# Attention weights packed on the host instead of transposed by DMA on the chip

### What is the reference?

```python
def proj(W):                                   # W is (out, in): 2048 x 1024
    y = jnp.einsum('bnd,ed->bne', X, W)
    return y.reshape(B, N, H, 2 * dh).transpose(0, 2, 1, 3)
Q = proj(Wq); K = proj(Wk); V = proj(Wv)       # dh = 128, 256 columns a head
A1 = Q1 @ K1 * scaling; A2 = Q2 @ K2 * scaling # halves of each head
attn = softmax(A1) - lam * softmax(A2)
O = rms_norm(attn @ V)
out = jnp.einsum('bne,de->bnd', O, Wo)         # Wo is (1024, 2048)
x = x + layernorm(out)                         # X above is layernorm(x)
x = x + layernorm(moe(layernorm(x)))
```

### Which lines change?

Wq, Wk, Wv and Wo are laid out on the host as (head, 128, 2048), each head's block in the very order of its SBUF tile. A load is still eight slices of 128 x 1024 float32 through two staging buffers and eight casts on VectorE, but a cast writes straight into s_wqT, s_wkT, s_wvT or s_woTh. The 64 transposes of a load, the buffers s_wsb and the semaphores ds_wt are gone. TensorE waits for the casts of its head in place of the transposes. The staging buffers alternate over all loads. VectorE, no longer SyncE, waits for the matmuls that last read the buffers, and for the store of the previous head's part of Wo.

```diff
-    wq = dram_in("wq", (EH * H, D)); wk = dram_in("wk", (EH * H, D))
-    wv = dram_in("wv", (EH * H, D)); wo = dram_in("wo", (D, EH * H))
+    wq = dram_in("wq", (H, 128, 2 * 1024)); wk = dram_in("wk", (H, 128, 2 * 1024))
+    wv = dram_in("wv", (H, 128, 2 * 1024)); wo = dram_in("wo", (H, 128, 2 * 1024))
...
     def head_weight_load(h, par, prev_qkv_t):
-        p.need("y", prev_qkv_t)
-        idx = 0
-        for wi, (wsrc, dstbuf) in enumerate([(wq, s_wqT[par]), (wk, s_wkT[par]),
-                                             (wv, s_wvT[par]), (wo, None)]):
+        toks = []
+        p.need("v", prev_qkv_t)
+        for wi, (wp, dstbuf) in enumerate([(wq, s_wqT[par]), (wk, s_wkT[par]),
+                                           (wv, s_wvT[par]), (wo, s_woTh)]):
             for c in range(2):
...
                 p.need("s", wcv_tok[sp])
...
+                p.dma("s", s_wsf[sp][:], wp.ap()[h][:, c * 1024:(c + 1) * 1024],
+                      ds_w[sp])
                 p.need_dma("v", ds_w[sp])
-                p.need_dma("v", ds_wt[0])
-                p.need_dma("v", ds_wt[1])
-                tcv = p.prod("v", lambda v, sp=sp: v.tensor_copy(s_wsb[sp][:], s_wsf[sp][:]))
+                if wi == 3 and c == 0:
+                    p.need_dma("v", ds_wos)
+                tcv = p.prod("v", lambda v, sp=sp, dstbuf=dstbuf, c=c: v.tensor_copy(
+                    dstbuf[:, c * 1024:(c + 1) * 1024], s_wsf[sp][:]))
                 wcv_tok[sp] = tcv
-                p.need("y", tcv)
-                if wi < 3:
-                    for j in range(ND):
-                        p.dma("y", dstbuf[:, j * 256 + c * 128: j * 256 + (c + 1) * 128],
-                              s_wsb[sp][:, j * 128:(j + 1) * 128], ds_wt[par], transpose=True)
...
+                toks.append(tcv)
+        conv_done[par] = toks
+        p.need("y", toks[-1])
...
-        p.need_dma("t", ds_wt[par])
+        p.need("t", *conv_done[par])
...
+def _pack_attn_w(wq, wk, wv, wo):
+    HH = wq.shape[0] // 256
+    def pk(w):
+        return np.ascontiguousarray(
+            w.reshape(HH, 2, 128, 8, 128).transpose(0, 4, 3, 1, 2)).reshape(HH, 128, 2048)
+    woP = np.ascontiguousarray(
+        wo.reshape(8, 128, HH, 2, 128).transpose(2, 4, 3, 0, 1)).reshape(HH, 128, 2048)
+    return pk(wq), pk(wk), pk(wv), woP
```

More of the change, by code:

```diff
@@ L210, in build_program @@
     ds_w = [p.dma_sem(f"ds_w{i}") for i in range(2)]
-    ds_wt = [p.dma_sem(f"ds_wt{i}") for i in range(2)]
     ds_ott = p.dma_sem("ds_ott")
@@ L287, in build_program @@
     s_wsf = [sb(f"s_wsf{i}", [128, 1024], F32) for i in range(2)]
-    s_wsb = [sb(f"s_wsb{i}", [128, 1024], BF16) for i in range(2)]
     s_wqT = [sb(f"s_wqT{i}", [128, ND * 256], BF16) for i in range(2)]
@@ L334, in build_program @@
     wcv_tok = [None, None]
-    wtb_done = [None, None]
+    hw_idx = [0]
+    conv_done = {0: [], 1: []}
     def head_weight_load(h, par, prev_qkv_t):
-        p.need("y", prev_qkv_t)
-        idx = 0
-        for wi, (wsrc, dstbuf) in enumerate([(wq, s_wqT[par]), (wk, s_wkT[par]),
-                                             (wv, s_wvT[par]), (wo, None)]):
+        toks = []
+        p.need("v", prev_qkv_t)
+        for wi, (wp, dstbuf) in enumerate([(wq, s_wqT[par]), (wk, s_wkT[par]),
+                                           (wv, s_wvT[par]), (wo, s_woTh)]):
@@ L342, in head_weight_load @@
             for c in range(2):
-                sp = idx % 2
-                idx += 1
+                sp = hw_idx[0] % 2
+                hw_idx[0] += 1
                 p.need("s", wcv_tok[sp])
-                if wi < 3:
[L347 to L352, removed]
+                p.dma("s", s_wsf[sp][:], wp.ap()[h][:, c * 1024:(c + 1) * 1024],
+                      ds_w[sp])
@@ L372, in head_weight_load @@
-        p.need_dma("y", ds_wt[par])
+                toks.append(tcv)
+        conv_done[par] = toks
+        p.need("y", toks[-1])
         for ch in range(2):
@@ L1264 @@
     X = np.ascontiguousarray(np.asarray(L0_attn_X, dtype=np.float32))
+    wqP, wkP, wvP, woP = _pack_attn_w(
+        np.asarray(L0_attn_Wq, np.float32), np.asarray(L0_attn_Wk, np.float32),
+        np.asarray(L0_attn_Wv, np.float32), np.asarray(L0_attn_Wo, np.float32))
     base = {
-        "wq": np.ascontiguousarray(np.asarray(L0_attn_Wq, np.float32)),
-        "wk": np.ascontiguousarray(np.asarray(L0_attn_Wk, np.float32)),
-        "wv": np.ascontiguousarray(np.asarray(L0_attn_Wv, np.float32)),
-        "wo": np.ascontiguousarray(np.asarray(L0_attn_Wo, np.float32)),
+        "wq": wqP, "wk": wkP, "wv": wvP, "wo": woP,
         "lq1": np.ascontiguousarray(np.asarray(L0_attn_lambda_q1, np.float32)),
```

### Where does the old version spend its time?

The page is one execution under the profiler, slowest core; times in us unless marked ns, Lnnn a source line. Parts: engine busy times, 40 slices in busy tenths (PEclk is TensorE's granted clock), DMA queues, the critical chain, the costliest instruction groups (busy, mean ns, idle before and its releaser), DMA issues.

```text
span 6251.6 us, 52289 instructions; the slowest of 8 cores (6182.4 to 6251.6 us)
## 1 busy us (share of the span) xinstructions
PE 2800.6 (45%) x16633; PEld 1766.4 (28%) x16857; DVE 1629.7 (26%) x4599; ACT 1158.9 (19%) x1987; POOL 44.4 (1%) x86
## 2 busy tenths in 40 slices
PE   0006363554626353674430025555555555565554
PEld 0003232232414131443210013334333433343222
DVE  1103122221312221323331831112212221122434
ACT  0003232141405041434000001111111111111000
POOL 0000000000000000000000000000000000000000
PEclk9977666666757676867765567778777877778888
DMA  1120101001010101000310026655656566653101
GB/s 47 54 66 9 47 10 38 19 25 32 7 51 6 53 5 53 4 11 18 131 63 19 0 82 174 168 156 154 174 166 172 147 180 171 169 151 95 41 28 37
DMA packets 294223, 473.89 MB, mean 76 GB/s; under 512 B 181028, under 2 KB 197702, under 8 KB 285766
## 3 DMA queue, kind: packets, MB, share of 16 engines
q1 hardware_dynamic: 230822, 235.36, 12.5%
q10 hardware_dynamic: 52224, 167.79, 8.6%
q0 software_dynamic: 10912, 67.39, 5.9%
HBM read 474.67 MB, written 29.36 MB: 81 GB/s over the span
## 4 chain that ended last, share of the span: by engine, by line
PE 33%; DMA 26%; SPq 16%; DVE 13%; ACT 5%; issue 4%; DVEq 2%; ACTq 1%; POOLq 0%
DMA s_wf<-w 18%; SPq L85 16%; PE pO L520 9%; PE pS L1193 4%; DMA s_otT<-s_otil 3%; ACT s_w2c L957 3%; PE pO L995 2%; PE pQ L1061 2%; PE pQ L403 2%; PE pQ L527 2%; DVE s_m L802 1%; PE pA L403 1%; PE pA L527 1%; DVEq L74 1%; DVE s_ohs L1181 1%
## 5 line engine op out<-in xcount | busy, mean ns | idle before, releaser
L520 PE MATMUL pO<-s_v,s_et 128*128 128x257 bf16 x4096 | 684.5, 305 | 427.7 <-ACT s_et L511 395.8
L520 PEld LDWEIGHTS pO<-s_v,s_et 128*128 128x128 bf16 x4096 | 440.6, 108 | 650.7 <-issue 538.9
L403 PE MATMUL pQ<-s_xnT,s_wqT 128*128 128x512 bf16 x248 | 79.3, 491 | 1089.1 <-DVE s_qt L411 719.2
L957 ACT ACTIVATE s_w2c<-s_wf 128x1024 bf16<-128x1024 f32 x256 | 270.4, 1056 | 1591.6 <-DMA s_wf<-w 1591.6
L1061 PE MATMUL pQ<-s_xgT,s_w2c 128*128 128x256 bf16 x1024 | 199.7, 377 | 689.0 <-ACT s_gs L1077 689.0
L511 ACT ACTIVATE s_et<-pQ,s_bias 128x512 bf16<-128x512 f32 x512 | 339.2, 689 | 98.3 <-PE pQ L497 49.0
L403 PEld LDWEIGHTS pQ<-s_xnT,s_wqT 128*128 128x128 bf16 x256 | 30.0, 120 | 1137.3 <-issue 1130.2
L511 ACT ACTIVATE s_et<-pA,s_bias 128x512 bf16<-128x512 f32 x512 | 342.0, 690 | 37.1 <-PE pA L527 17.8
L1061 PEld LDWEIGHTS pQ<-s_xgT,s_w2c 128*128 128x128 bf16 x1024 | 130.6, 131 | 747.5 <-issue 701.1
L1193 PE MATMUL pS<-s_ye,s_ohs 128*128 128x512 bf16 x994 | 257.7, 401 | 122.5 <-DVE s_ohs L1181 98.4
L943 DVE CAST s_w1c<-s_wf 128x1024 bf16<-128x1024 f32 x256 | 173.0, 691 | 510.8 <-DMA s_wf<-w 510.7
(11 more groups left out here) (196 smaller groups left out, 3912.3 us busy)
## 6 DMA issues: line engine op xcount, KB each, us to landing
s_wf<-w ACTq DMA_DIRECT2D x256, 512.0 KB, 4.5
s_wf<-w SPq DMA_DIRECT2D x256, 512.0 KB, 6.7
s_w3c<-w POOLq DMA_DIRECT2D x64, 1024.0 KB, 11.2
s_xstage<-x SPq DMA_DIRECT2D x16, 512.0 KB, 3.6
s_wsf<-wq ACTq DMA_DIRECT2D x16, 512.0 KB, 4.0
s_wsf<-wk ACTq DMA_DIRECT2D x16, 512.0 KB, 3.6
s_wsf<-wv ACTq DMA_DIRECT2D x16, 512.0 KB, 3.5
s_wsf<-wo ACTq DMA_DIRECT2D x16, 512.0 KB, 3.6
```

What stands on the lines that cost most here:

```text
L403: ins = t.matmul(bank[:], wbuf[:, j * 256 + et * 128: j * 256 + et * 128 + 128], s_xnT[:, j * T + qc * 512: j * T + (qc + 1) * 512], start ...
L520: return t.matmul(pO[qt][:, 0:257], s_et[:, kt * 512 + qt * 128: kt * 512 + qt * 128 + 128], s_v[:, kt * 257:(kt + 1) * 257], start=(kt == ...
L957: tok = p.prod("s", lambda s, qtr=qtr, par=par: s.activation(s_w2c[par][:, qtr * 1024:(qtr + 1) * 1024], s_wf2[:], AF.Copy))
```

### How fast was the old version?

| what | before |
| --- | --- |
| time, median of 2 runs | 6198.02 us (6193.22 to 6202.82) |
| the profiled execution's own time | 6253.18 us |
| its span (core 4, the slowest) | 6251.6 us |
| PE / DVE / ACT busy | 2800.6 / 1629.7 / 1158.9 us (45% / 26% / 19%) |
| share of the chain that ended last: PE / DMA / SyncE's queue / DVE | 33% / 26% / 16% / 13% |
| packets of the hardware DMA queue q1 | 230822 |
| DMA packets under 512 B | 181028 of 294223 |

### Did it help?

Faster: a run takes 9.3% less time than it did.

| what | before | after |
| --- | --- | --- |
| time, median | 6207.59 us (10 runs, 6177.6 to 6260.75) | 5655.45 us (11 runs, 5609.04 to 5755.15) |
| ratio to before, 95% interval | 1 | 0.9073 (0.9028 to 0.9117) |
| profiled execution, spans of the cores | 6182.4 to 6251.6 us | 5597.5 to 5648.7 us |
| DMA packets under 512 B | 181028 | 99108 |

The change is faster by 9.3%: 0.0927 x 6207.59 is 575 us, beside the 587 us net of the prediction. In some runs the cores of one die had a lower granted clock and took longer; the ratio leaves such runs out, and of a profile with such a die the other die is read.

What follows compares the result with a forecast made beforehand. Each head's start was taken as bound by the weight load, whose casts, held by transposes, precede the projection evictions. Six loads save 458 us, the start 149 us, clock gives back 20 us: 6198 - 607 + 20, about 5610 us, range 5560 to 5665.

Steps and rivals of the forecast that it cites:

- 587 us net: Whole kernel: 607 us saved by shorter weight loads, less about 20 us given back for the clock.
- The path: Head starts: all of a load's length lies on the path, as TensorE, ScalarE and VectorE wait; 607 us saved.
- The price of a transposed slice: Weight loads before the change: each cast is held by eight transposes of the slice before it, about 12 us a slice.
- the new load: Between heads: a load spans three 4.6 us periods and a cast, 14.5 us, saving 76 us; six save 458 us.
- The start: Two loads before head 0: seven periods, a cast and about 5 us for a store, 38 us, saving 149 us.
- The clock: Attention: granted clock, 0.70 after an idle stretch at 0.50, may fall somewhat with less rest; about 20 us given back.
- its worst case: Attention granted 0.50 throughout: 183 us becomes at most 256 us a head, ending near 6175 us; chance within 2% 0.025.

### Why was the prediction right?

**The main cause.** The kernel lost its 575 us as waits in VectorE's queue. The eight casts of the next head's weight load stood there ahead of this head's projection evictions, and each cast waited until the eight DMA transposes of the slice before it had landed. So TensorE and ScalarE stood for some 91 us in each of six gaps between heads, and VectorE for all but the 5.5 us of its casts. With the packed weights kept, and the transposes and their waits put back, the time was that of the kernel before (ratio 1.0009, 0.9980 to 1.0038, against 0.9073 for the change). With the transposes kept for heads 2 to 7 and no engine held by them it stayed at 0.9126 (0.9075 to 0.9177). So it was the wait, neither the transposes as work nor the layout in HBM.

**The path, right.** The prediction took all of the load's length as lying on the path, because TensorE fills four banks and then needs an eviction. On core 1 the gaps between heads fell from 547.4 to 134.6 us and the start by 139.1, together 551.9 of the 561.4 us by which that core's span fell. With each load's casts spread over the attention of the head before, the remaining gaps went to 0, which shows that the gap hangs on the casts' place in the queue.

**The price of a transposed slice, right.** It was read as about 12 us, and with the waits put back the casts were 11.8 us apart. One transpose held SyncE's queue for 1.23 us in the trace of before and landed 2.3 us after its issue (medians). Seven such issues, the eighth one's 2.3 us and the cast's 0.69 us add up to 11.6 us. The Trainium skill's page "VectorE: DVE Perf Modes", in "The three transpose paths", gives 1309 ns for a 128 x 128 bf16 DMA transpose; the queue's 1.23 us agrees within 6%, the 2.3 us to landing do not, and the page does not say which of the two it means.

**The step that was mis-sized: the new load.** The prediction gave a load three periods of 4.6 us and a cast, 14.5 us, from a slice landing in 3.6 us, and so 76 us saved for each of six loads. On core 1 the six gaps saved 412.8 us where 458 were forecast, 45 us short, about 69 us a gap. The load between heads 0 and 1 shows where the missing 8 us of a gap went (68.5 saved, not 76.4). It took 18.5 us from first cast to last, 4.0 more than forecast: the pairs began at 577.07, 582.80, 588.46 and 593.47, a period of 5.5 us and not 4.6, and the last cast came 2.1 us after its pair's first, not 0.7. The first pair was not loaded already: ScalarE's queue issues it only behind the head's last activation (571.66), so VectorE stood 3.5 us for it, 1.7 more than before. And before the change the load took 88.7 us on this core, where the forecast used the 90.9 us of core 4.

The 3.6 us had been measured with mostly one slice in flight, since the transposes held the next one back; after the change two are in flight and land in 4.3 to 5.7 us. With the second held back until the first was cast, slices landed in 3.5 to 4.3 us again, and one load, now a slice at a time, grew to 32.0 us, near the 33 worked out from 3.6. The trace of before held a pair too: the first two slices of a load are issued together, and over the loads of heads 2 to 7 and all cores they landed in 3.6 and 4.6 us (medians). An estimate with 4.6 in place of 3.6 is a period of 5.6 us, beside the 5.5 measured. So the step that failed is the landing time: it was carried over from a stretch whose load the change was about to alter.

The Trainium skill, on its page "DMA: Bandwidth & Descriptors", in "Anatomy of one DMA — SWDGE (gpsimd) path", describes a transfer as a fixed 2.0 us and its bytes at 436 GB/s. It says this of the GpSimd path, while these slices come from ScalarE's queue; an estimate by it is 2.0 + 1.2 = 3.2 us for a slice alone, under the 3.5 to 4.3 measured so.

**The start, nearly right.** It was to save 149 us and saved 139.1 on core 1. The sixteen casts took 41.1 us where 38 were forecast; the first of them came 3.7 us later than before (283.12 and 279.46); and in the kernel before they had taken 183.8 us on this core, not core 4's 187.4.

**The clock, given back for nothing.** The prediction gave back 20 us, since attention with less rest ahead of it might get a lower clock. No such loss came. On the four cores whose clock in the attention was 0.78 to 0.81 in every head of both kernels, projections and attention took 1826.9 to 1835.2 us before, with rests of 91 to 93 us ahead of heads 1 to 6, and 1822.8 to 1825.7 us after the change, with rests of 21 to 26 us. And in the kernel before one core's attention ran at 0.71 in 178 us and at 0.81 in 163.8 us after the same rest of about 91 us: the rest does not set it. Nor did its worst case come, attention at 0.50 throughout. The 0.50 of the gaps, the lower of the two levels, goes with TensorE standing idle, in the gaps of 22.6 us too.

**What was luck.** The 20 us given back and the loads sized too small point opposite ways, and so the sum was closer than its terms. Start and gaps together saved 547 to 572 us over the eight cores, where 607 were forecast; 587 us net were forecast, and 575 came by the ratio.

### What carries over to other kernels?

When work for the next stage is written into an engine's queue ahead of this stage's work, its price is the whole length of its waits, however little the engine does in them; look at which wait ends last there, and ask both what makes it long and whether it has to stand there. A transfer's landing time holds for the number of transfers in flight at which it was read: if a change puts two in flight where there was one, take the pair's period from a stretch that has two (here, the start of each load), or leave room for it.

### What was not expected of the hardware?

A load's 64 DMA transposes take 82 us of SyncE's queue, and run beside projections and attention without a price clear of the noise: attention 164.0 us at a clock of 0.81 with them, 163.8 us without. They cost what waits for them, and that can be something far off in the same queue: 128 of them ahead of head 0's attention output held it for 46.3 us.

Two 512 KB loads in flight on one core land in 4.3 to 5.7 us each, where one alone lands in 3.5 to 4.3 (medians), with all eight cores loading in either case; two are still much better, 19.9 us a load against 33.2 (medians over cores and heads).

The attention's mean clock is about 0.71 in some heads and 0.81 in others of the same core and the same kernel, worth about 15 us a head. Both fall to 0.50, the lower of the two levels, in places; they differ in what is granted between, 0.81 in the one and 1.00, the higher level, in the other. Two stretches of the kernel after on core 1, the first in head 1's attention, the second in head 4's:

```profile
707.00:734.00 27.00, 22.89 (x143) 15.18 (x141) 5.22 (x18) 17.32 (x28) 0.00 (x0) 0.81 0.00 1
1489.00:1512.00 23.00, 19.49 (x146) 14.02 (x144) 4.66 (x16) 16.59 (x29) 0.00 (x0) 1.00 0.02 3
```

The low heads came on two neighbouring cores at a time: on cores 0 and 1 of the profiled execution after, while cores 2 and 3 of their die ran all heads at 0.79 to 0.81, and on cores 0 and 1 and cores 4 and 5 before. What sets it off stays open; the length of the rest before the head does not.
